# Attention with one 32-bit exponential per key tile, stationary values and a separate sum for the denominators

## The diff under test

ScalarE takes one exponential per key tile, in 32 bits, into a ring of four. The values become one 32-bit tensor, stationary on TensorE, and the exponentials move through in 32 bits: even key tiles sum into partitions 0 to 63, odd ones into 64 to 127 of two banks. GpSimd adds the eight exponential tiles; a product with a column of ones gives the denominators. ScalarE copies one half out, VectorE adds the other, TensorE transposes the result back to tokens. The denominators and transposes of a sequence are issued in the turns of the next (t 1 and 2), and the loops of TensorE and ScalarE over sequences are unrolled.

```diff
-                    act.wait_ge(hi_used, b * TILES + t + 1)
-                    nc.scalar.activation(Phi[:, t % PART_RING, :], banks(2 * (t % 2), 2), ACT.Exp).then_inc(phi_done, 1)
-                    act.wait_ge(plo_done, b * TILES + t + 1)
+                    if t % 2 == 0:
+                        act.wait_ge(p_used, b * (TILES // 2) + t // 2 + 1)
+                    act.wait_ge(p_added, b * TILES + t + 1)
                     nc.scalar.activation(P32[:, t % P_RING, :], banks(2 * (t % 2), 2), ACT.Exp).then_inc(exp_done, 1)
...
+            def attended(b):
+                act.wait_ge(class_used, b + 1)
+                nc.scalar.activation(half1[:, :], banks(4, 2)[64:128, :], ACT.Copy).then_inc(half_copied, 1)
+                act.wait_ge(den_done, b + 1)
+                nc.scalar.activation(outT[64:65, :], banks(4, 2)[64:65, :], ACT.Copy).then_inc(den_copied, 1)
...
+            def add_halves(b):
+                dve.wait_ge(half_copied, b + 1)
+                nc.vector.tensor_tensor(outT[0:D, :], banks(4, 2)[0:D, :], half1[:, :], ALU.add).then_inc(outT_added, 1)
...
             with dve.Fori(1, B - 1) as b:
                 class_maxima(b + 1)
-                tile_maxima(b + 1, 0, 1)
+                add_halves(b - 1)
+                tile_maxima(b + 1, 0, 3)
+                normalise(b - 1)
+                tile_maxima(b + 1, 3, 4)
                 second_centre(b - 1)
-                tile_maxima(b + 1, 1, 2)
+                tile_maxima(b + 1, 4, 6)
                 norm_variance(N2 + b - 1, 128, TILES)
-                tile_maxima(b + 1, 2, 5)
+                tile_maxima(b + 1, 6, 7)
                 second_scale(b - 1)
-                tile_maxima(b + 1, 5, TILES)
+                tile_maxima(b + 1, 7, TILES)
                 all_maxima(b + 1)
-                normalise(b)
...
-                    nc.gpsimd.tensor_tensor(Plo[:, t % PART_RING, :], P32[:, t % P_RING, :], Phi[:, t % PART_RING, :],
-                                            ALU.subtract).then_inc(plo_done, 1)
+            def sum_parts(b, first, last):
+                for t in range(max(first, 1), last):
+                    if t == 1:
+                        pool.wait_ge(den_done, b)
                     pool.wait_ge(exp_done, b * TILES + t + 1 + SCORE_RING)
+                    if t == 1:
+                        nc.gpsimd.tensor_tensor(Psum, P32[:, 0, :], P32[:, 1, :], ALU.add).then_inc(p_added, 2)
+                    else:
+                        pool.wait_ge(p_added, b * TILES + t + P_RING)
+                        nc.gpsimd.tensor_tensor(Psum, Psum, P32[:, t % P_RING, :], ALU.add).then_inc(p_added, 1)
...
+                sum_parts(b, 0, 3)
+                add_attention(b - 1)
+                sum_parts(b, 3, 4)
                 rstd(N2 + b - 1, 128, TILES)
+                sum_parts(b, 4, TILES)
...
-            def values_high(b, t):
-            def values_low(b, t):
+            def values(b, t):
+                pe.wait_ge(exp_done, b * TILES + t + 2 + SCORE_RING)
                 if t == 0:
                     pe.wait_ge(acc_free, b + 1)
+                for k in range(2):
+                    for h in range(2):
+                        last = nc.tensor.matmul(ps[64 * h:64 * h + 64, 4 + k, :], V32[:, b * TILES + t + h, 0:D],
+                                                P32[:, (t + h) % P_RING, 512 * k:512 * k + 512], start=(t == 0), stop=(t == TILES - 2 and h != k))
+                last.then_inc(p_used, 1)
...
+                for k in range(2):
+                    last = nc.tensor.matmul(ps[64 * k:64 * k + 64, 4 + k, :], Vc[:, 0:D], Pc[b % 2][:, 512 * k:512 * k + 512], start=False, stop=True)
+                last.then_inc(class_used, 1)
+
+            def denominators(b):
+                pe.wait_ge(outT_added, b + 1)
+                pe.wait_ge(p_added, (b + 1) * TILES + P_RING)
+                for k in range(2):
+                    nc.tensor.matmul(ps[64:65, 4 + k, :], ones[:, :], Psum[:, 512 * k:512 * k + 512], start=True, stop=False)
+                    last = nc.tensor.matmul(ps[64:65, 4 + k, :], Vc[:, D:D + 1], Pc[b % 2][:, 512 * k:512 * k + 512], start=False, stop=True)
+                last.then_inc(den_done, 1)
+
+            def token_sums(b):
+                pe.wait_ge(den_copied, b + 1)
                 for i in range(TILES):
-                    nc.tensor.matmul(sum_tile(i), Pc[:, 128 * i:128 * i + 128], Vc[:, :],
-                                     start=False, stop=False, skip_group_check=True)
+                    last = nc.tensor.transpose(ps[:, 4 + i // 4, (D + 1) * (i % 4):(D + 1) * (i % 4 + 1)],
+                                               outT[0:D + 1, 128 * i:128 * i + 128], ident32[0:D + 1, 0:D + 1])
+                last.then_inc(out_done, 1)
...
-                    for n in turns[0:-1]:
+                    for n in turns:
                         turn(b + 1, n)
-                    values_high(b, t)
-                    for n in turns[-1:]:
-                        turn(b + 1, n)
+                    if t + 2 < TILES:
+                        scores(b, t + 2)
+                    if t == 1 and not (isinstance(b, int) and b == 0):
+                        denominators(b - 1)
+                    if t == 2 and not (isinstance(b, int) and b == 0):
+                        token_sums(b - 1)
+                    if t == 3:
+                        values(b, 0)
+                    if t in (4, 6):
+                        values(b, t - 2)
                     if not more and t < len(LAST_SIDE):
                         beside(LAST_SIDE[t])
-                    if t + 2 < TILES:
-                        scores(b, t + 2)
-                    if t > 0:
-                        values_low(b, t - 1)
-                class_values(b)
                 if more:
                     first_scores(b + 1)
-                values_low(b, TILES - 1)
+                values(b, TILES - 2)
+                class_values(b)
...
             attend(B - 1, False)
+            denominators(B - 1)
+            token_sums(B - 1)
```

More of the change, by code:

```diff
@@ L67, in build @@
         AD, AE = ALL * D, ALL * E * E
-        P32 = later(4 * SEQ, 2 * SEQ).rearrange("p (r n) -> p r n", r=2)
-        Phi, Plo = (later(2 * SEQ * k, 2 * SEQ).bitcast(F16).rearrange("p (r n) -> p r n", r=4) for k in range(2))
+        P32 = later(0, 4 * SEQ).rearrange("p (r n) -> p r n", r=4)
         hid = later(0, 4 * SEQ).rearrange("p (r n) -> p r n", r=4)
@@ L81, in build @@
         eterm = later(own + 2 * AD + 2 * AE + SEQ, SEQ)
+        Psum = esum
+        outT = eterm
+        half1 = later(4 * SEQ, SEQ)[0:D, :]
+        class_p = later(5 * SEQ, SEQ)[0:1, :]
         ident32 = sb("ident32", [128, 128])
@@ L108, in build @@
         qcol = sb("qcol", [128, 2])
-        Vh = sb("Vh", [128, B * TILES, D + 1], F16)
-        Vl = sb("Vl", [128, B * TILES, D + 1], F16)
+        V32 = sb("V32", [128, B * TILES, D + 1])
+        ones = sb("ones", [128, 1])
         Vc = sb("Vc", [1, D + 1])
[L112 to L115, removed]
+        Pc = [sb("Pc", [1, SEQ]), class_p]
+        Pz = sb("Pz", [128, B * 33])
         Pzc = sb("Pzc", [1, B])
@@ L208, in build @@
         score_done = sem("score_done")
-        phi_done = sem("phi_done")
         exp_done = sem("exp_done")
[L211 to L215, removed]
+        p_used = sem("p_used")
+        p_added = sem("p_added")
+        class_used = sem("class_used")
+        half_copied = sem("half_copied")
+        outT_added = sem("outT_added")
+        den_done = sem("den_done")
+        den_copied = sem("den_copied")
+        out_done = sem("out_done")
         acc_recip = sem("acc_recip")
@@ L258, in build @@
         ocls_step = sem("ocls_step")
-        PART_RING, P_RING, SCORE_RING = 4, 2, 2
+        P_RING, SCORE_RING = 4, 2
         USES = (12, 11)
@@ L464, in exponentials @@
                     act.wait_ge(score_done, b * TILES + t + 1)
-                    act.wait_ge(hi_used, b * TILES + t + 1)
-                    nc.scalar.activation(Phi[:, t % PART_RING, :], banks(2 * (t % 2), 2), ACT.Exp).then_inc(phi_done, 1)
-                    act.wait_ge(plo_done, b * TILES + t + 1)
+                    if t % 2 == 0:
+                        act.wait_ge(p_used, b * (TILES // 2) + t // 2 + 1)
+                    act.wait_ge(p_added, b * TILES + t + 1)
                     nc.scalar.activation(P32[:, t % P_RING, :], banks(2 * (t % 2), 2), ACT.Exp).then_inc(exp_done, 1)
                     if t == 0:
-                        act.wait_ge(lo_used, b * TILES + PART_RING)
+                        if b >= 2:
+                            act.wait_ge(den_done, b - 1)
                         for k in range(2):
                             act.wait_ge(side_full[k], side(b, 11, k))
-                            nc.scalar.activation(Pc[:, 512 * k:512 * k + 512], ps[0:1, 6 + k, :], ACT.Exp).then_inc(side_free[k], 1)
-                    if t == 2 and not (isinstance(b, int) and b == 0):
```

(91 more changed lines are left out.)

## What the kernel has to compute

```python
h = tok_ref(x, W)                                   # (4, 1024, 64)
h = concatenate([broadcast(cls_tok), h], axis=1)    # (4, 1025, 64)
xn = layernorm(h)
Q = xn @ Wq.T + bq;  K = xn @ Wk.T + bk;  V = xn @ Wv.T + bv
attn = Q @ K.T / 8
bias = sum(beta[n] * cos(2 * pi * abs(i - j) / T[n]) for n in range(2))
scores = softmax(attn + bias, axis=-1)
h = h + scores @ V
h = h + moe_ffn(layernorm(h))                       # 8 experts, top 2, exact GELU
```

## Baseline

| what | value |
|---|---|
| time, median of 3 (range) | 431.12 us (429.21 to 439.48) |
| span of the profiled execution | 426.8 us |
| TensorE busy | 329.9 us, 77% |
| VectorE busy | 318.6 us, 75% |
| ScalarE busy | 193.0 us, 45% |
| GpSimd busy | 194.6 us, 46% |
| exponential to 16 bits (L467) | 32 times, 1017 ns each |
| exponential to 32 bits (L470) | 32 times, 1015 ns each |
| subtraction on GpSimd (L984) | 32 times, 2192 ns each |

### Profiler output for the unedited kernel

How to read it: one execution, slowest core, us unless ns; L and a number is a source line. 1 busy time by engine, 2 the same in 40 slices (tenths; PEclk the granted TensorE clock), 3 DMA queues, 4 the chain that set the end, 5 groups by cost and what they waited for, 6 DMA issues and landing times.

```text
span 426.8 us, 7024 instructions
## 1 busy us (share of the span) xinstructions
PE 329.9 (77%) x2575; PEld 185.0 (43%) x2575; DVE 318.6 (75%) x380; ACT 193.0 (45%) x214; POOL 194.6 (46%) x96
## 2 busy tenths in 40 slices
PE   3789999395998799797784946778966797659745
PEld 3364665351366365465661422344422443235313
DVE  3523655879862864937669896889999999997993
ACT  1022243041676476667636454254655255524610
POOL 0001101100385596769552644265566646663660
PEclk9979999655799899999989896599999899988986
DMA  8999790000000000000000000000000000001001
GB/s 179 213 214 214 145 172 3 0 0 0 2 2 2 0 1 0 0 0 2 3 2 0 0 2 1 0 2 2 25 2 0 0 25 0 0 0 26 0 0 26
DMA packets 19752, 13.48 MB, mean 32 GB/s; under 512 B 9781, under 2 KB 19318, under 8 KB 19732
## 3 DMA queue, kind: packets, MB, share of 16 engines
q1 hardware_dynamic: 19132, 12.89, 15.3%
q10 hardware_dynamic: 600, 0.31, 0.4%
HBM read 12.14 MB, written 1.05 MB: 31 GB/s over the span
## 4 chain that ended last, share of the span: by engine, by line
issue 34%; DVE 24%; PE 24%; POOL 12%; DMA 2%; ACT 2%; ACTq 1%; POOLq 0%; DVEq 0%
PE ps L1195 5%; PE ps L1379 5%; DVE KB L803 5%; POOL xs L1006 4%; POOL QB L1001 4%; DVE mpart L715 3%; PE ps L1360 3%; DVE KA L800 3%; POOL xs L984 3%; PE ps L1396 2%; DMA qcol<-negmask_dram 2%; DVE mpart L690 2%; DVE xs L906 2%; DVE QA L800 2%; PE ps L1209 2%
## 5 line engine op out<-in xcount | busy, mean ns | idle before, releaser
L1001 POOL TENSOR_TENSOR QB<-xs,QA 128x1024 f16<-128x1024 f32 x32 | 74.6, 2331 | 79.3 <-DVE QA L800 79.3
L538 ACT ACTIVATE xs<-ps,b_sb 128x1024 f32<-128x1024 f32 x64 | 69.0, 1110 | 69.7 <-PE ps L1360 52.6
L803 DVE TENSOR_TENSOR KB<-xs,KA 128x1024 f16<-128x1024 f32 x32 | 92.2, 2880 | 1.1
L984 POOL TENSOR_TENSOR xs<-xs 128x1024 f16<-128x1024 f32 x32 | 69.6, 2192 | 44.5 <-ACT xs L470 42.0
L1379 PE MATMUL ps<-QA,parts 128*64 128x512 f16 x128 | 42.9, 420 | 24.5 <-DVE KB L803 15.0
L961 POOL TENSOR_TENSOR stats<-stats,minus_half 128x8 f32<-128x8 f32 (+2 forms) x9 | 14.3, 1592 | 79.1 <-DVE stats L611 79.0
L467 ACT ACTIVATE xs<-ps 128x1024 f16<-128x1024 f32 x32 | 32.5, 1017 | 24.9 <-PE ps L1195 24.2
L1379 PE MATMUL ps<-KA,parts 128*64 128x512 f16 x128 | 43.2, 422 | 0.0
L1360 PE MATMUL ps<-FA,WA 128*128 (+1 forms) x128 | 42.4, 416 | 1.0 <-ACT xs L538 1.0
L1360 PE MATMUL ps<-FA,WB 128*128 (+1 forms) x128 | 41.0, 404 | 0.0
L1051 PE MATMUL ps<-xs,G 128*128 (+2 forms) x96 | 35.4, 521 | 2.8 <-SPq L365 1.7
(11 more groups left out here) (197 smaller groups left out, 654.2 us busy)
## 6 DMA issues: line engine op xcount, KB each, us to landing
xs<-x_dram SPq DMA_DIRECT2D x6, 1024.0 KB, 13.5
xs<-x_dram SPq DMA_DIRECT2D x4, 512.0 KB, 11.5
w1f<-w_dram SPq DMA_DIRECT2D x2, 512.0 KB, 6.1
out_dram<-h_tok SPq DMA_DIRECT2D x3, 256.0 KB
wf_sb<-wf_dram SPq DMA_DIRECT2D x1, 630.0 KB
xs<-x_dram SPq DMA_DIRECT2D x8, 64.0 KB, 13.0
KA<-ktab_dram SPq DMA_DIRECT2D x4, 128.0 KB, 2.9
w_sb<-w_dram SPq DMA_DIRECT2D x1, 512.0 KB, 8.3
```

The lines of the kernel that those rows point to most:

```text
L538: nc.scalar.activation(hid[:, x % 4, :], banks(2 * (x % 2), 2), ACT.Gelu, bias=b1_sb[:, n:n + 1], scale=1.0 / WSCALE).then_inc(gelu_done, 1)
L803: nc.vector.tensor_tensor(low(x), hid[:, x % 4, :], high(x), ALU.subtract).then_inc(h_lo[1], 1)
L984: nc.gpsimd.tensor_tensor(Plo[:, t % PART_RING, :], P32[:, t % P_RING, :], Phi[:, t % PART_RING, :], ALU.subtract).then_inc(plo_done, 1)
L1001: nc.gpsimd.tensor_tensor(low(x), hid[:, x % 4, :], high(x), ALU.subtract).then_inc(h_lo[0], 1)
```

## Measured

Change in run time: +10.5%.

The changed kernel takes 476.7 us (median of 4, 476.17 to 477.2); the kernel before, beside it, 432.45 us (median of 4). Some executions of a kernel run more than 1.5% longer than its fastest, at a lower granted clock (here 439.48 us against 429.21), and the ratios leave these out. The ratio is 1.105 (95% interval 1.098 to 1.113): 10.5% slower, some 45 us. The prediction was 441 us with a range to 459.

A forecast was written before the change was run, and what follows sets the result against it. TensorE was taken to set the pace, at 27.4 us a sequence. 431 us plus 3 for the first three sequences, 5.5 for the tail and 1.5 for the later second norm gave 441 us, range 427 to 459.

The forecast's parts named there:

- The price of TensorE's work: TensorE, per sequence of attention: 14.2 us of products and transposes added, 7.8 us removed.
- The two column halves: Value products on TensorE: if the halves overlap in 32 bits as in 16, four groups cost 2.15 us each, 8.6 us.
- The step that failed: TensorE in attention: work rises by 6.4 us to 27.4, the old period; first three sequences lose about 1 us each.
- GpSimd's load: GpSimd per sequence: seven 32-bit sums, 19.5 us, a 3.4 us wait for denominators and 3 us other work, about 26.
- The last sequence and the tail: End of attention: a later second norm holds the last sequence about 1.5 us; denominators, row copy and transposes add 5.5 us.
- The halved exponentials: ScalarE in attention: loses eight exponentials of about 1.02 us per sequence, said not to be the only limit.
- The prediction's way to the faster side: Attention: full column-half overlap (6.9 us) and fewer waits give 24 us sequences, 420 us total; faster by over 2%, chance 0.12.
- the price from the other stage: GpSimd in attention: seven 32-bit sums replace eight subtractions of 2.19 us, at up to 2.78 us each, 19.5 us.

## Afterwards

### Why the prediction was wrong

The main cause of the loss of some 45 us has two parts. The larger is the 32-bit products that TensorE gained. With the value products at 16-bit length and the four 512-column products for the denominators of each sequence replaced by two of 4 columns, order and waits unchanged, the kernel took 449.5 us in place of 476.7, 27 us less. This was for some 40 us of product work (an estimate from their lengths in the trace), so not all of it stood in series; the 27 us also hold what these products cost through the granted clock. The smaller part is the new order, in which each sequence is finished inside the next one: in that lightened kernel TensorE was busy for 91.3 us of attention, less than the 101.3 us before the change, and it was still 4.1% slower than the kernel before, about 18 us. That this part runs through the chain described below is read from the traces and was not taken away by itself.

- **The price of TensorE's work** was right. I put 14.2 us added per sequence and 7.8 removed; measured in the second sequence are three value groups of 1.9 us and one of 2.7 (at a lower clock), 8.3 us, the class key 1.0, the denominators 3.8 and the transposes 0.5, so 13.6. The two column halves overlapped in 32 bits as they had in 16: a group took 1.87 us where I had put 2.15.
- **The step that failed** was "TensorE's work rises by 6.4 us to 27.4, the old period", from which I let the first three sequences lose about 1 us each. That takes the old 27.2 us as a period with 6 us of TensorE slack which new work could fill. There was hardly any: the kernel before with its score products issued twice, 6.9 us more per sequence and nothing else changed, became 6.5% slower (28 us for 27.5 us of work). TensorE's 4.0 us of idle time in the third sequence were waits, 3.3 us for maxima of VectorE and 0.5 for the class token's exponential, and 3.0 us of them were still there with the added work. The second and third sequences grew by 9.9 and 10.6 us, not 1. Not every product stood in series, though: with the value products alone at 16-bit length, some 22 us of work less, the kernel took 468.1 us, 8.6 us less.
- **The chain behind the denominators** was missing from the sum. I counted GpSimd's load (26 us, with a wait of 3.4 for the denominators, below the period) and not its place; it waited 15.2 us for them in the second sequence. The denominators (3.8 us), two sums held up by them, the addition of attention and the start of VectorE's norm stand one after the other from 146.7 to 159.7 us, and the maxima that feed TensorE come after them, 21.8 us into the sequence. With the denominators' products cut to 4 columns they came 17.7 us into it, and with the value products at 16-bit length as well at 17.8; that sequence still took 31.2 us, not 27.2 to 28.3.
- **The last sequence and the tail** I put at 1.5 and 5.5 us; they came to 20.0. The second norm of the third sequence started 10.7 us later in its stretch than before. A subtraction that TensorE's next transposes need stood behind it in VectorE's queue, and TensorE waited 8.4 us for it (2.9 before). The gate ended later too, and the last denominators stood behind it: TensorE had idled 3.0 us, the granted clock fell to 0.5 (1.2 GHz), and the four products took 6.95 us in place of 3.8.
- **The clock** was not in the sum. It was 0.91 and 0.95 in the middle sequences and 0.79 in the last (0.94, 1.00 and 0.97 before). With the denominators' products cut to 4 columns, 3.6 us of work less, the middle ones ran at 1.00 and shortened by 5.3 to 5.7 us. In the second, 1.6 us of this are the last score and value products, which had run at 0.50. What the clock costs the whole kernel no run shows; with the value products alone made shorter it fell to 0.67 in the last sequence, and that sequence took 59.1 us and not 56.2.
- **The halved exponentials** freed ScalarE by 5 us a sequence and brought no time. Shortening its new 8.1 us wait for the denominators brought none either: with the copy moved behind two more exponentials that wait fell to 2.8 us, other waits took its place and the time stayed (478.4 us, 1.111 against 1.105). The prediction's way to the faster side, 420 us by shorter waits, had counted on ScalarE.

### What to carry to other kernels

Idle time of an engine between short waits for other engines need not be room for more work. Before moving work onto such an engine, ask for each piece whether something waits for it there; doubling an existing product in the old kernel would have shown the price of work in that place at once. When the end of one round is moved into the next, follow it through every in-order queue it passes: here denominators, sums, norm and maxima stood in series, whatever the engines' loads. And shortening a wait of 8 us may bring nothing: look whether another engine closes the same chain.

### What the runs showed of the hardware

- Two column halves overlap fully in 32 bits with different moving data: eight records of a value group in 1.87 us, where two records of one product over one column took 0.95.
- A 32-bit sum of two 128x1024 tiles on GpSimd took 2.35 to 2.38 us in attention and 2.78 in the feed-forward part; the price from the other stage was 17% too high, and no run shows why the two differ.
- In the last sequence of the changed kernel TensorE's granted clock was 1.00 up to 226 us. From 227 to 239 us it was 0.50: TensorE had run the single-column products of the denominators for 3.9 us and then idled 1.4, and it stood idle for 8.4 us within that time. From 240 to 259 us the clock was 1.00 again, and after an idle time of 3.0 us it fell to 0.50 once more, in the last denominators. These took 6.95 us where the same four products took 3.8 at a clock of 1.00.
